# Self attention of a decoder layer: Q and K two batches ahead, head norms through DMA and Pool, the bias added by Pool, the difference product behind the job

### What does this kernel compute?

```python
def self_attention(x):                      # x: layer-normed (8, 512, 256), 8 heads, two halves of 16
    q = (x @ Wq.T).reshape(b, n, H, 2, DH).transpose(0, 2, 3, 1, 4)
    k = (x @ Wk.T).reshape(b, n, H, 2, DH).transpose(0, 2, 3, 1, 4)
    v = (x @ Wv.T).reshape(b, n, H, 2 * DH).transpose(0, 2, 1, 3)
    L1 = einsum(l2norm(q[:, :, 0]), l2norm(k[:, :, 0])) * cos_scale
    L2 = einsum(l2norm(q[:, :, 1]), l2norm(k[:, :, 1])) * cos_scale
    G = tanh(delta_gain * (L1 - L2))
    attn = softmax(L1 + G) - lambda_full * softmax(L2 - G)
    y = attn @ v
    y = y * rsqrt(mean(y * y) + RMS_EPS) * subln_weight * 0.5
    return y @ Wo.T + bo                    # added to x by the caller
```

### What was edited?

The input, Q and K of batch b+2, instead of b+1, are made in batch b, in its slots 21 to 29, and those of batches 0 and 1 ahead of the first tile (SELF_AHEAD). The sums of squares of batch b+1 stand in slots 0 and 1. The floored sums go by DMA to DRAM and back in another layout (128 x 128), Pool takes their inverse square root with three Newton steps, and DMA writes it out and reads it back, each row for 16 partitions. The products sx, VectorE's reciprocal and ScalarE's square root are gone. Pool adds the bias to the residual once per batch, in place of one product per output tile. On ScalarE a head's products are copied ahead of the tanh. On TensorE the difference product of the next tile follows the values and the job, where it stood ahead of both. VectorE's statistics and normalising move to slots 7 and 16. Buffers, semaphores and the host's constants are changed accordingly and left out here.

```diff
@@ -53,12 +53,15 @@
 SELF_JOBS = (
-    (0, "xT", 0), (1, "xT", 1), (2, "head", 7), (3, "q", 0), (4, "q", 1), (5, "k", 0), (6, "head", 0), (7, "k", 1),
-    (8, "ss", 0), (9, "v", 0), (10, "head", 1), (11, "ss", 1), (12, "v", 1), (14, "head", 2), (16, "sx", 0),
-    (17, "sx", 1), (18, "head", 3), (19, "sx", 2), (20, "sx", 3), (21, "yT", 0), (22, "head", 4), (23, "yT", 1),
-    (25, "o", 0), (26, "head", 5), (27, "o", 1), (30, "head", 6))
-NEXT, BEFORE = {"xT", "q", "k", "ss", "sx", "v"}, {("head", 7), ("yT", 0), ("yT", 1), ("o", 0), ("o", 1)}
-SQRT_SLOT = 13
+    (0, "ss", 0), (1, "ss", 1), (2, "head", 7), (4, "v", 0), (6, "head", 0), (8, "v", 1), (10, "head", 1),
+    (14, "head", 2), (15, "yT", 0), (16, "yT", 1), (18, "head", 3), (19, "o", 0), (20, "o", 1), (21, "xT", 0),
+    (22, "head", 4), (23, "xT", 1), (25, "q", 0), (26, "head", 5), (27, "q", 1), (28, "k", 0), (29, "k", 1),
+    (30, "head", 6))
+SELF_AHEAD = (
+    (0, "xT", 0), (1, "xT", 1), (2, "q", 0), (3, "q", 1), (4, "k", 0), (5, "k", 1), (6, "ss", 0), (7, "ss", 1),
+    (8, "v", 0), (9, "v", 1))
+AFTER_NEXT, NEXT = {"xT", "q", "k"}, {"ss", "v"}
+BEFORE = {("head", 7), ("yT", 0), ("yT", 1), ("o", 0), ("o", 1)}
...
@@ -127,18 +130,20 @@
-def schedule(listed, before):
-    ahead = Jobs(listed, (0, 0), lambda kind, n: kind in NEXT)
-    first = Jobs(listed, ahead.used, lambda kind, n: (kind, n) not in before)
-    each = len(listed) // 2
+def schedule():
+    ahead = Jobs(SELF_AHEAD, (0, 0))
+    second = Jobs(SELF_AHEAD, ahead.used, lambda kind, n: kind in AFTER_NEXT)
+    first = Jobs(SELF_JOBS, second.used, lambda kind, n: (kind, n) not in BEFORE)
+    each = len(SELF_JOBS) // 2
     def middle(b):
-        return Jobs(listed, [u + (b - 1) * each for u in first.used])
-    last = Jobs(listed, middle(B - 2).used, lambda kind, n: kind not in NEXT)
-    behind = Jobs(listed, last.used, lambda kind, n: (kind, n) in before)
-    return ahead, first, middle, last, behind
+        return Jobs(SELF_JOBS, [u + (b - 1) * each for u in first.used])
+    sixth = Jobs(SELF_JOBS, middle(B - 3).used, lambda kind, n: kind not in AFTER_NEXT)
+    last = Jobs(SELF_JOBS, sixth.used, lambda kind, n: kind not in AFTER_NEXT and kind not in NEXT)
+    behind = Jobs(SELF_JOBS, last.used, lambda kind, n: (kind, n) in BEFORE)
+    return ahead, second, first, middle, sixth, last, behind
...
@@ -316,10 +326,28 @@
+            def spread_norms(n, jobs):
+                k, count = jobs.of["ss", 1][2:]
+                sp.wait_ge(job_read[k], 1 + count)
+                for j in range(4):
+                    sp.dma_start(scr_n[0, H * j:H * j + H], norm[32 * j:32 * j + H]).then_inc(norm_written, 16)
+                sp.wait_ge(norm_written, at(n, 64, 64))
+                sp.dma_start(norm2, scr_n[0].rearrange("r (a s) -> (r a) s", a=4)).then_inc(norm_read, 16)
+                sp.wait_ge(inverse_ready, n + 1)
+                sp.dma_start(scr_n[1].rearrange("r (a s) -> (r a) s", a=4), inverse).then_inc(inverse_written, 16)
+                sp.wait_ge(inverse_written, at(n, 16, 16))
+                for j in range(4):
+                    sp.dma_start(sq[:, j], scr_n[1, H * j:H * j + H].rearrange("g (o s) -> g o s", o=1
+                                                                              ).broadcast_to([H, DH, S])
+                                 ).then_inc(spread_ready, 16)
...
                     sp.wait_ge(heads_ready, at(n, 128, 0))
+                    if not isinstance(n, int):
+                        sp.wait_ge(l_ps, n * TILES * 2 - TILES * 2)
                 sp.wait_ge(parts_ready, 1 + at(n, 4, 4))
...
@@ -338,12 +366,14 @@
+            ahead, second, first, middle, sixth, last, behind = schedule()
+            spread_norms(0, ahead)
             spread_heads(0, 0)
+            spread_norms(1, first)
             spread_heads(1, 1)
...
-                    sp.wait_ge(l_ps, (2 * bb + par + 1) * TILES * 2)
+                    spread_norms(2 * bb + 2 + par, middle(2 * bb + 1 + par))
                     spread_heads(2 * bb + 2 + par, par)
...
@@ -488,8 +520,6 @@
                     pe.wait_ge(sq_ready, at(n, 4, 2 * i + 2))
-                elif kind == "sx" and i == 0:
-                    pe.wait_ge(norm_ready, n + 1)
                 elif kind == "head":
...
@@ -508,9 +538,6 @@
                         last = nc.tensor.matmul(o[32 * j:32 * j + 32], gather16, sq[:, j], start=True, stop=True)
-                elif kind == "sx":
-                    r = slice(32 * i, 32 * i + 32)
-                    last = nc.tensor.matmul(o, spread16[r], norm[r], start=True, stop=True)
                 elif kind == "head":
...
@@ -520,9 +547,7 @@
                             last = nc.tensor.matmul(ot, lhs[:, c, (2 * i + t) * P:(2 * i + t + 1) * P], w[:, c],
-                                                    start=(c == 0), stop=(c == KC - 1 and kind == "v"))
-                        if kind == "o":
-                            last = nc.tensor.matmul(ot, ones_row[:], bo_row[:], start=False, stop=True)
+                                                    start=(c == 0), stop=(c == KC - 1))
                 last.then_inc(job_ps[k], 1)
...
@@ -553,11 +578,6 @@
                                          heads[r, 2 * par, h, :], start=True, stop=True).then_inc(l_ps, 1)
-                    if t + 1 < TILES:
-                        difference(T, par, t + 1)
-                    elif more:
-                        pe.wait_ge(heads_ready, at(b, 128, 256))
-                        difference(T + TILES, 1 - par, 0)
                     if t >= LAG:
...
@@ -565,6 +585,11 @@
                         self_job(job, jobs, *job_sequence(job, b, par))
+                    if t + 1 < TILES:
+                        difference(T, par, t + 1)
+                    elif more:
+                        pe.wait_ge(heads_ready, at(b, 128, 256))
+                        difference(T + TILES, 1 - par, 0)
...
@@ -576,18 +601,22 @@
-            ahead, first, middle, last, behind = schedule(SELF_JOBS, BEFORE)
-            for job in ahead.each(NEXT):
+            ahead, second, first, middle, sixth, last, behind = schedule()
+            for job in ahead.each(AFTER_NEXT | NEXT):
                 self_job(job, ahead, 0, 0)
+            for job in second.each(AFTER_NEXT):
+                self_job(job, second, 1, 1)
             for kind, n in (("v", 0), ("v", 1)):
...
             self_sequence(0, 0, first, False, True)
-            with pe.Fori(0, B // 2 - 1) as bb:
+            with pe.Fori(0, B // 2 - 2) as bb:
                 for par in (1, 0):
...
                     self_sequence(b, par, middle(b), True, True)
+            self_sequence(B - 3, 1, middle(B - 3), True, True)
+            self_sequence(B - 2, 0, sixth, True, True)
             self_sequence(B - 1, 1, last, True, False)
...
@@ -859,8 +888,6 @@
                     ins = nc.scalar.activation(xnT[:, i], JOB[k], ACT.Copy)
-                elif kind == "sx":
-                    ins = nc.scalar.activation(sq[:, i], JOB[k], ACT.Copy)
                 elif kind == "v":
...
@@ -875,11 +902,6 @@
-            def norms(jobs):
-                act.wait_ge(job_read[jobs.of["ss", 1][2]], 1 + jobs.of["ss", 1][3])
-                nc.scalar.activation(norm, norm, ACT.Sqrt, scale=HAT ** 2).then_inc(norm_ready, 1)
...
@@ -888,40 +910,43 @@
                 for t in range(TILES):
+                    if t % NB == 1 and t > 1:
+                        head_products(b, t // NB - 1)
+                    elif t == 1 and before:
+                        head_products(b - 1, H - 1)
                     if t + 1 < TILES:
...
                         tanh(T + TILES, 0)
-                    if t % NB == 1 and t > 1:
-                        head_products(b, t // NB - 1)
-                    elif t == 1 and before:
-                        head_products(b - 1, H - 1)
                     exps(T, t)
...
                     job = jobs.slot.get(t, " ")
-                    if job[0] in ("xT", "sx", "v", "yT"):
+                    if job[0] in ("xT", "v", "yT"):
                         evacuate_job(job, job_sequence(job, b, par)[1])
-                    if t == SQRT_SLOT and ("ss", 0) in jobs.of:
-                        norms(jobs)
-            ahead, first, middle, last, behind = schedule(SELF_JOBS, BEFORE)
+            ahead, second, first, middle, sixth, last, behind = schedule()
             for job in ahead.each({"xT", "q", "k"}):
...
                     square(job)
-            for job in ahead.each({"v", "sx"}):
-                if job[:2] == ("v", 1):
-                    norms(ahead)
+            for job in ahead.each({"v"}):
                 evacuate_job(job, 0)
+            for job in second.each({"xT", "q", "k"}):
+                if job[0] == "xT":
+                    evacuate_job(job, 1)
+                else:
+                    square(job)
             tanh(0, 0)
             self_sequence(0, 0, first, False, True)
```

(82 more changed lines are left out.)

### What did one profiled run look like?

One profiled execution on the slowest core, in us unless ns is written; L12 is line 12 of the kernel. 1 busy time (PEld: TensorE's weight loads), 2 busy tenths in 40 slices (PEclk: granted clock), 3 DMA queues, 4 the chain that ended last, 5 costly groups with the idle time before them and its releaser, 6 DMA issues.

```text
span 1915.6 us, 23857 instructions
## 1 busy us (share of the span) xinstructions
PE 1633.7 (85%) x6816; PEld 692.8 (36%) x6816; DVE 1085.8 (57%) x2115; ACT 936.0 (49%) x1213; POOL 403.4 (21%) x643
## 2 busy tenths in 40 slices
PE   3288999999999999954888888888889878899999
PEld 1022232323232322322233343333333345557666
DVE  3166776667676767734777777777777410021220
ACT  1176777777777776711354545545555600032221
POOL 2203131212222221017323424244241000000000
PEclk9599999999999999967798889999999999999999
DMA  3303030303030303003332233332322236500000
GB/s 137 71 1 72 1 72 1 73 0 71 0 72 0 72 0 72 1 33 115 98 109 84 73 90 97 102 90 76 100 65 72 57 83 153 149 11 21 12 22 23
DMA packets 92505, 117.40 MB, mean 61 GB/s; under 512 B 8546, under 2 KB 82851, under 8 KB 91139
## 3 DMA queue, kind: packets, MB, share of 16 engines
q1 hardware_dynamic: 87938, 107.23, 20.8%
q10 hardware_dynamic: 4480, 9.18, 1.9%
HBM read 82.43 MB, written 33.95 MB: 61 GB/s over the span
## 4 chain that ended last, share of the span: by engine, by line
PE 67%; DVE 9%; issue 6%; DMA 6%; POOL 5%; ACT 4%; SPq 3%; ACTq 0%; DVEq 0%; POOLq 0%
PE psum L541 10%; PE psum L641 6%; PE psum L808 6%; PE psum L799 6%; PE psum L667 6%; PE psum L653 5%; PE psum L507 3%; PE psum L531 3%; PE psum L631 3%; PE psum L554 3%; PE psum L522 3%; PE psum L618 3%; DMA heads<-scr_k 2%; PE psum L749 2%; DVE mx L1376 2%
## 5 line engine op out<-in xcount | busy, mean ns | idle before, releaser
L1277 DVE SCALAR_TENSOR_TENSOR SS<-psum,cs,G 128x512 f32<-128x512 f32 x512 | 358.6, 746 | 250.7 <-PE psum L554 173.8
L1376 DVE TENSOR_REDUCE mx<-psum 128x1 f32<-128x512 f32 x512 | 334.8, 687 | 117.6 <-PE psum L641 113.7
L933 ACT ACTIVATE PP<-psum 128x1024 f32<-128x1024 f32 x256 | 259.8, 1021 | 219.9 <-PE psum L653 203.3
L855 ACT ACTIVATE PP<-SS 128x1024 f32<-128x1024 f32 x256 | 270.3, 1056 | 80.4 <-DVE SS L1277 78.3
L541 PE MATMUL psum<-PP,v 128*64 128x512 f32 x1024 | 289.1, 644 | 2.6 <-ACT PP L855 0.8
L641 PE MATMUL psum<-heads 96*128 96x512 bf16 x512 | 196.0, 416 | 57.1 <-DVE mx L1376 53.7
L849 ACT ACTIVATE G<-psum,cs 128x512 f32<-128x512 f32 x256 | 175.1, 684 | 125.0 <-PE psum L531 116.2
L531 PE MATMUL psum<-heads 128*128 128x512 f16 x256 | 104.0, 406 | 84.3 <-DMA heads<-scr_k 42.4
L653 PE MATMUL psum<-heads 99*128 99x512 bf16 x508 | 162.7, 405 | 13.1 <-issue 11.4
L667 PE MATMUL psum<-PP,vx 128*32 128x512 f32 x1024 | 143.0, 632 | 5.2 <-ACT PP L933 5.2
L641 PEld LDWEIGHTS psum<-heads 96*128 96x128 bf16 x512 | 51.4, 101 | 243.6 <-DVE mx L1376 194.9
(11 more groups left out here) (190 smaller groups left out, 2011.4 us busy)
## 6 DMA issues: line engine op xcount, KB each, us to landing
scr_xk<-part SPq DMA_DIRECT2D x96, 128.0 KB
heads<-scr_xk SPq DMA_DIRECT2D x32, 384.0 KB, 4.1
heads<-scr_q SPq DMA_DIRECT2D x32, 256.0 KB, 5.8
heads<-scr_k SPq DMA_DIRECT2D x32, 256.0 KB, 6.6
v<-in_mask SPq DMA_DIRECT2D x8, 1024.0 KB, 4.9
scr_k<-part SPq DMA_DIRECT2D x48, 128.0 KB
scr_xq<-part SPq DMA_DIRECT2D x48, 128.0 KB
heads<-scr_xq SPq DMA_DIRECT2D x32, 192.0 KB, 3.0
```

The costliest lines, as they stand in the source:

```text
L855: nc.scalar.activation(PP[:, kb // 2, 2 * (kb % 2):2 * (kb % 2) + 2], SS[:, kb % 2], ACT.Exp).then_inc(exp_done, 1)
L933: nc.scalar.activation(PP[:, kb % 2, 2 * p:2 * p + 2], psum[:, 2 * p:2 * p + 2], ACT.Exp, scale=float(XD) ** -0.5).then_inc(xexp_done, 1)
L1277: vec.scalar_tensor_tensor(SS[:, kb % 2, half], PAIR[kb % 2][half][:], cs[:, half, h:h + 1], G[:, kb % 2], ALU.mult, (ALU.add, ALU.subtrac ...
L1376: vec.tensor_reduce(mx[:, i % NB, 4 * g + i // NB:4 * g + i // NB + 1], MAXB[i % 2], AX.X, ALU.max, negate=True).then_inc(m_done, 1)
```

### What were the times without the change?

| | before |
|---|---|
| median of 3 runs | 1914.03 us (1912.93 to 1916.97) |
| profiled execution: time, span | 1917.42 us, 1915.6 us |
| PE busy | 1633.7 us (85%) |
| DVE busy | 1085.8 us (57%) |
| ACT busy | 936.0 us (49%) |
| POOL busy | 403.4 us (21%) |
| granted TensorE clock, mean | 0.928 |
| first tile of self attention starts | 91.4 us |
| last logit product of self attention starts | 815.5 us |

### What was expected?

TensorE was taken to be the limit during self attention. Gains of 73 us (seven batches), 2 (last batch) and 6 (batch 1's set), less 16 (later start), made 65 us: 1849 us, between 1828 and 1878 us.

### Faster or slower?

Faster: a run takes 4.1% less time than it did.

The changed kernel takes 1838.89 us (median of 4, 1838.66 to 1840.55), the kernel before 1915.5 us (median of 4) beside it: ratio 0.9594, 95% interval 0.9562 to 0.9626. It is 4% faster; forecast were 1849 us.

What follows compares the result with a forecast made beforehand.

Steps and rivals of the forecast that it cites:

- The stall per batch: Around ScalarE's square root in self attention, 13.2 us hold about 6.6 us of TensorE work; some 6.6 us lost per batch.
- Products off TensorE: Self attention: removing four spreading products saves 4.2 us per batch, and removing the bias products 2.1 us.
- The row that the forecast halved: Profile row of the bias products in self attention, from which the forecast took 2.1 us per batch.
- what is given back: Loss of 2.5 us a batch in self attention, from tiles without a job and the later difference product.
- ten tiles without a job: Ten self attention tiles instead of six have no job; ScalarE's tanh and exp set about 1.9 us there.
- The later difference product: In self attention the difference product comes behind the job; counted within the 2.5 us given back per batch.
- The danger that the forecast named: All 256 tiles wait 0.4 us for tanh, sum and exp: 102 us lost, about 1951 us; slower had chance 0.07.
- Batch 1's input, Q and K ahead of the first tile: Their 8 us of matmuls move to where TensorE waits for heads until 91 us; about 6 us gained.
- The start: Ahead of the first tile, four serial transfers and thirteen Pool operations for the norms move the start back about 16 us.
- That later batches hide this chain: Later batches have the norms in their first two slots, so the chain of transfers and Pool operations hides there.
- The last batch: The last self attention batch loses its bias products, gaining 2 us.
- the net gain per batch: Stall and removed products, 12.9 us, less 2.5 us given back: 10.4 us in each of seven batches, 73 us.

Runs made afterwards that it cites:

- the kernel without the stall: The kernel before without VectorE's reciprocal and with a scaled copy for ScalarE's square root: 1867.4 us, ratio 0.975.

### Why was the prediction right, and where its terms were off?

**The direction and the size.** Forecast were 1849 us (1828 to 1878), measured 1838.9 for 1915.5 before. The main cause of the gain is that the stall around the norms' inverse root is gone. In the kernel before with VectorE's reciprocal left out and a copy in the place of ScalarE's root, the same jobs in the same order took 1867.4 us for 1915.35: 48 of the 77 us, with nothing else of the change done. The other 29 us are the sum of smaller parts (products off TensorE, batch 1's Q and K ahead of the first tile, the wait for its heads, the end of the stage) less the later start: the first tile comes at 102.7 us, for 91.9 before and 88.1 in the kernel with the copy. These parts are read from the traces; Pool's bias and the new places of VectorE's statistics were not taken out by themselves.

**The stall per batch: 6.6 us forecast, right in size, and only in part in its cause.** The kernel with neither reciprocal nor root gives 46.4 us less between the first and last logit product (677.2 us for 723.6), 6.6 us for each of seven batches. The forecast put all of it on the square root, which needs another function table. It is a joint effect. With a copy for the root alone the kernel took 1887.46 us, 28 us less; without the reciprocal alone 1912.81 us, 2.5 less and inside the uncertainty; without both 48 us less. This is the place in the kernel before, in batch 4 (start us, us, engine, line, what; the last line with TensorE's wait before it):

```profile
411.99 3.35 DVE L1294 RECIPROCAL acc<-acc 128x512 f32<-128x512 f32 x1
417.89 1.28 ACT L881 ACT_TABLE_LOAD   x1
419.18 0.63 ACT L881 ACTIVATE acc<-acc 128x512 f32<-128x512 f32 x1
419.83 1.28 ACT L849 ACT_TABLE_LOAD   x1
421.12 0.69 ACT L849 ACTIVATE G<-psum,cs 128x512 f32<-128x512 f32 x1
421.87 0.61 PE L531 MATMUL psum<-heads 128*128 128x512 f16 x1 [4.49 <-ACT G L849]
```

ScalarE's part is two loads of 1.28 us and the root of 0.63 us; VectorE's is 3.35 us in which it adds up no tile; and TensorE, after standing 4.49 us, runs at 1.2 GHz instead of 2.4 (the granted clock is 0.57 from 422 to 427 us of the kernel before, near the half that 1.2 GHz is). The Trainium skill, ScalarE: Activation LUTs, section What ACT_TABLE_LOAD costs, gives 1283 ns for the load, and the traces agree. To it the page adds 1380 ns of drain for every switch, and here nothing of that is seen, so the measurement decides: the root ends at 419.81 us, the next load starts at 419.83, and tanh at 421.12, 0.01 us behind the load's end.

**Products off TensorE, 4.2 + 2.1 us a batch: right as durations, too high as a gain.** A product that spreads the norms took 1.05 us. The bias was under-read: slots (a slot is the time from one tile's first logit product to the next tile's) with an output projection fell from 5.0 to 3.5 us, 0.1 of it by the later difference product, so 2.9 us a batch. The row that the forecast halved, 4.2 us from 364 to 546 us, holds three such slots' products and not the four of two batches. With 26 products of a spreading product's size put back, the changed kernel took 21.8 us more from first to last logit product, 0.84 us each. But from the kernel without the stall to the changed one a middle batch gained only 2.4 us, from 86.6 to 84.1 us on average over batches 1 to 5, where 7.1 us of products left TensorE. So the step that missed is what is given back: forecast 2.5 us a batch, found 4.7. It is also not where the forecast put it. The forecast expected ten tiles without a job at 1.9 us, set by tanh and exp. Six of them ran at 1.65 us, TensorE's own pace. Most of the time went into the slot after them: with no job ahead TensorE reaches the next head's values before ScalarE has copied the last head out of the bank that the values are summed in. Slots 6, 10, 14 and 18 took 4.5, 3.4, 3.7 and 3.5 us on average where their products need 2.1; slots 22, 26 and 30, which follow a slot with a job, took 2.1. The page of the changed kernel has 42.4 us of waiting for that copy. It is not the new order of the tile that makes this loss: with the old order put back on both engines a middle batch took 84.9 us for 84.1, and TensorE stood for the tanh instead, 37.9 us between 91 and 740 us.

**The later difference product: the forecast counted it as a loss, and it is none.** With the product put back ahead of the values and the job, and nothing else, the kernel took 1863.44 us, 24.5 more. With ScalarE's copy put back behind the tanh as well, the time was 1845.0 us, the same as the changed kernel's within the intervals. So the late product makes room for the early copy. The danger that the forecast named, that it would make every tile wait 0.4 us, did not appear: six of the ten slots without a job ran at 1.65 us, the sum of their products.

**Batch 1's input, Q and K ahead of the first tile: 6 us forecast, about 9 found.** Seven batches made such a set before, and six do now. Batch 6, which no longer makes one, is 18.0 us shorter where a middle one is 9.0. Missing from the sum was the wait for the heads at the end of batch 0: its last slot fell from 10.4 to 1.7 us, another 8.7 us. It stood in the trace of the kernel before, inside the total of TensorE's waits for the heads:

```profile
PE psum L531 <- DMA heads<-scr_k: 42.4, 6, 32.9
```

**The start: 16 us later forecast, 10.8 measured.** The first batch's norms go through four transfers in series. Small transfers were put at 3 to 4 us each from the landing of eight large ones; three took 1.5 to 1.7 us. The fourth, a broadcast to 128 partitions, took 7.1 us. Newton's steps on Pool took 6.1 us. That later batches hide this chain came true: the only wait for the heads that is left is the one ahead of the first tile.

**The last batch: 2 us forecast, 1.7 in it and 8.8 behind it.** The forecast left out that the bias products of the last output tiles ran after the last tile, at the low clock (0.50 granted from 835 to 849 us), 1.16 us each, four of them, on the chain of waits. The output projections of the batch, from the first to the last, went from 13.5 us (835.41 to 848.9) to 6.6 us (763.21 to 769.8).

In the sum the gains that were put too low or left out (the heads of batch 0, the end, Q and K) and the cost of the start, put 5 us too high, outweighed the net gain per batch, put too high (10.4 us forecast, 9.0 found, seven times). That is why 1849 was 10 us too high. That it was no further off is in part luck, for these errors were up to 10 us each and went both ways.

### What carries over to other kernels?

A rare operation that needs another ScalarE table costs more than its loads when a tight loop hangs on that engine: count the loads, what queues in front of them on the engines beside, and the time that TensorE then spends at the low clock, and remove the cause in whole: here its two parts gained 28 us and nothing that can be told alone, and 48 us together. Work taken off the pacing engine pays only until the next one's order bites: after such a change look at which stretches between two tiles grew, not at the busy shares. And two changes of order that only make sense together have to be undone together before either is called good or bad.

### What did the runs show of the hardware that was not expected?

- A shorter wait can be followed by a longer slow stretch. In the kernel before TensorE stood 4.49 us and ran slow until 427 us, about 5 us; in the kernel without the reciprocal it stood 2.90 us and ran slow for about 16 us (133.5 to 149.9 us). The granted clock shows it too, 0.65 and 0.69 in the two stretches that hold it, and 1.00 behind (the kernel without the reciprocal: length, busy time of PE, PEld, DVE, ACT and POOL, then PEclk, DMA share, GB/s):

```profile
129.00:141.00 12.00, 9.10 (x26) 2.02 (x22) 4.52 (x10) 8.63 (x11) 0.00 (x0) 0.65 0.00 0
141.00:155.00 14.00, 14.00 (x38) 3.49 (x36) 6.60 (x12) 8.49 (x12) 7.55 (x8) 0.69 0.00 1
155.00:165.00 10.00, 9.62 (x42) 2.46 (x41) 7.93 (x15) 8.43 (x12) 4.57 (x5) 1.00 0.21 66
```

- The clock also moves stages that an edit leaves alone: the same cross attention took 601.6 us in the changed kernel at a granted clock of 0.91, and 595.1 us at 0.93 with products put back in the self attention. Kernels that differ by some 10 us in total have to be compared stage by stage.
- The difference product, one f16 matrix of 128 x 512, shows 0.22 us when it follows a job's f32 products and 0.32 us ahead of the values. So where a short product stands among long ones changes what it costs: slots with a Q or K job took 3.46 us for 3.57, those with a transpose 2.13 for 2.24, and 14 of the 22 slots with a job in a middle batch show that 0.1 us.
